# A graph-attention kernel: one fused operation for the mask add and the row maximum, four attention groups, and a reordered pipeline

## The diff under test

- VectorE makes, for each of the 12 heads, one `tensor_tensor_reduce` of 128 columns: it reads the scores and the mask, writes the negated sum (`neg_logits`) and gives the minimum of it, which is the negated maximum. The two separate steps are gone. `logits_ready` counts four groups of three heads for each graph.
- ScalarE's exponentials read `neg_logits` with scale -1.0. It makes 6 of 12 in the graph's own slot, where it made 5.
- TensorE issues all scores of a graph in one run at the head of the slot, the transposes of the probabilities after the second unit and not the third, and the attention product after waits for both halves of the transposed probabilities. The v projection of a graph comes one pair earlier, as the fourth unit of each slot.
- The bias of v is added where v is copied out of PSUM. GpSimd's `x_bv` addition is gone. The residual add stays on GpSimd and reads x.
- VectorE's order is new: the score step stands first in the slot, then normalization, the rounding of x and the scaling. The work behind the attention product is one slot nearer, and the pipeline drains in one pair less.
- The load of `bv_row` and `ident` follows those of xT and adj.

```diff
+            def scores(p, par, s):
+                if graph_exists(p, s, 2):
+                    pe.wait_ge(probsT_a, 2 * p + s - 1)
+                    pe.wait_ge(probsT_b, 2 * p + s - 1)
+                elif graph_exists(p, s, 1):
+                    pe.wait_ge(logits_ready, J * (2 * p + s))
+                for c in range(C):
                     if s == 0:
                         pe.wait_ge(qk_copied, 6 * p + 4 + c)
                     for j in range(J):
                         rows = slice(HD * j, HD * j + HD)
                         mm = pe.matmul(ps_score[:, j, c * N:(c + 1) * N], qT[par][rows, c, s * N:(s + 1) * N],
                                        kT[par][rows, c, s * N:(s + 1) * N], start=True, stop=True)
-                if chunks[-1] == C - 1:
-                    mm.then_inc(scores_done, 1)
-
...
@@ -241,12 +213,11 @@
                 mm.then_inc(att_done, 1)
 
             def turn_probs(p, s):
-
-                if graph_exists(p, s, 0):
-                    pe.wait_ge(logits_ready, 2 * p + s + 1)
                 for j in range(J):
+                    if graph_exists(p, s, 0):
+                        pe.wait_ge(logits_ready, J * (2 * p + s) + j + 1)
                     if j % (J // 2) == 0:
-                        pe.wait_ge(probs_ready, 4 * p + 2 * s - 1 + j // (J // 2))
+                        pe.wait_ge(probs_ready, 2 * (2 * p + s) - 1 + j // (J // 2))
                     for c in range(C):
                         mm = pe.transpose(ps_score[:, j, c * N:(c + 1) * N], probs[1 - s][:, j, c, :], ident[:])
                     if j == J // 2 - 1:
@@ -254,74 +225,89 @@
                 mm.then_inc(turned_b, 1)
 
             def attend(p, par, s):
-
                 pe.wait_ge(probsT_a, 2 * p + s)
+                pe.wait_ge(probsT_b, 2 * p + s)
+                pe.wait_ge(v_copied, 2 * p + s)
                 if graph_exists(p, s, 2):
                     pe.wait_ge(attT_copied, 2 * p + s - 1)
-                if s:
...
+            def project_qk(r, par, u, bank, first):
+
+                m = u % C
                 n = 0
                 for c in range(C):
-                    if isinstance(p, int) and p == 0:
-                        pe.wait_ge(w_ready, C * (u // 3) + c + 1)
-                    for w_half, x_half in passes:
-                        if u < 6:
-                            m = u % C
-                            mm = pe.matmul(ps_proj[:, u % 2, 0:W2], w_half[:, u // C, c, m * P:(m + 1) * P],
-                                           x_half[par][:, c, :], start=(n == 0), stop=(n == 3 * C - 1))
-                        else:
-                            mm = pe.matmul(ps_proj[:, u % 2, 0:D], x_half[par][:, c, (u - 6) * N:(u - 5) * N],
-                                           w_half[:, 2, c, :], start=(n == 0), stop=(n == 3 * C - 1))
...
             def slot(p, par, s):
-
                 if graph_exists(p, s, 0):
-                    scores(p, par, s, (0,))
+                    scores(p, par, s)
+                if isinstance(p, int) and p == 0 and s == 0:
+                    for g in range(2):
+                        pe.wait_ge(qk_copied, 5 + g)
+                        project_v(0, g, True)
                 unit(p, par, s, 0)
-                if graph_exists(p, s, 0):
-                    scores(p, par, s, (1, 2))
-                if graph_exists(p, s, 2):
-                    turn_back(p, par, s)
+                if graph_exists(p, s, 2):
+                    turn_back(p, s)
                 unit(p, par, s, 1)
-                unit(p, par, s, 2)
                 if graph_exists(p, s, 1):
                     turn_probs(p, s)
+                unit(p, par, s, 2)
                 unit(p, par, s, 3)
                 if graph_exists(p, s, 1):
                     attend(p, par, s)
...
+                b = 2 * p + s - back
+                if first == 0 and graph_exists(p, s, back + 2):
+                    act.wait_ge(turned_b, b - 1)
                 for i in range(first, last):
-                    if i == H // 2:
-                        act.wait_ge(max_ready, 4 * p + 2 * (s - back) + 2)
                     j, c = i // C, i % C
-                    e = act.activation(probs[t][:, j, c, :], logits[t][:, j, c, :], ACT.Exp,
-                                       bias=neg_max[t][:, i:i + 1],
+                    if c == 0:
+                        act.wait_ge(logits_ready, J * b + j + 1)
+                    e = act.activation(probs[t][:, j, c, :], neg_logits[t][:, j, c, :], ACT.Exp,
+                                       bias=neg_max[t][:, i:i + 1], scale=-1.0,
                                        accum_out=row_sum[(2 * par + s - back) % 4][:, j, c:c + 1])
                     if i in (H // 2 - 1, H - 1):
                         e.then_inc(probs_ready, 1)
...
+            def copy_unit(p, par, s, n):
+                if pair_exists(p + 1):
+                    copy_qk(p + 1, 1 - par, 3 * s + n, n % 2)
+
...
             def copy_attT(p, s):
 
-                act.wait_ge(attT_done, 2 * p + s)
-                if graph_exists(p, s, 3):
-                    act.wait_ge(att_done, 2 * p + s - 2)
-                act.copy(attT[1 - s][:].rearrange("p c n -> p (c n)"), ps_attT[:, 0:D]).then_inc(attT_copied, 1)
+                act.wait_ge(attT_done, 2 * p + s - 1)
+                if graph_exists(p, s, 4):
+                    act.wait_ge(att_done, 2 * p + s - 3)
+                act.copy(attT[s][:].rearrange("p c n -> p (c n)"), ps_attT[:, 0:D]).then_inc(attT_copied, 1)
 
             def slot(p, par, s):
-                units = ((2, 3, 4, 5) if s else (None, None, 0, 1)) if pair_exists(p + 1) else (None,) * 4
-
-                def copy_unit(n):
-                    if units[n] is not None:
-                        copy_qk(p + 1, 1 - par, units[n])
-
+                if graph_exists(p, s, 2):
+                    copy_attT(p, s)
                 if graph_exists(p, s, 1):
-                    exps(p, par, s, 1, 5, 8)
-                copy_unit(0)
+                    exps(p, par, s, 1, 6, 9)
+                copy_unit(p, par, s, 0)
                 if graph_exists(p, s, 1):
-                    exps(p, par, s, 1, 8, H)
-                copy_unit(1)
-                copy_unit(2)
+                    exps(p, par, s, 1, 9, H)
+                copy_unit(p, par, s, 1)
                 if graph_exists(p, s, 1):
                     copy_probsT(p, s)
                 if graph_exists(p, s, 0):
-                    exps(p, par, s, 0, 0, 2)
-                copy_unit(3)
+                    exps(p, par, s, 0, 0, 3)
+                copy_unit(p, par, s, 2)
                 if graph_exists(p, s, 0):
-                    exps(p, par, s, 0, 2, 3)
-                if graph_exists(p, s, 1):
-                    copy_attT(p, s)
-                if graph_exists(p, s, 0):
-                    exps(p, par, s, 0, 3, 5)
+                    exps(p, par, s, 0, 3, 6)
 
...
@@ -464,41 +439,36 @@
                 if s == 0:
                     dve.wait_ge(mask_ready, p + 1)
                 if graph_exists(p, s, 2):
-                    dve.wait_ge(probs_ready, 4 * p + 2 * s - 2)
-                of_graph = mask[par][:, s, :].unsqueeze(1).unsqueeze(1).broadcast_to([P, J, C, N])
-                dve.tensor_tensor(logits[s][:], ps_score[:, :, 0:D].rearrange("p j (c n) -> p j c n", c=C),
-                                  of_graph, ALU.add).then_inc(logits_ready, 1)
-
-            def make_max(p, s, half):
-
-                dve.wait_ge(logits_ready, 2 * p + s + 1)
-                rows = slice(half * J // 2, (half + 1) * J // 2)
-                dve.tensor_reduce(neg_max[s][:, half * H // 2:(half + 1) * H // 2],
-                                  logits[s][:, rows].rearrange("p j c n -> p (j c) n"), AX_X, ALU.max,
-                                  negate=True).then_inc(max_ready, 1)
+                    dve.wait_ge(probs_ready, 2 * b - 2)
+                dve.memset(gate[:], 0.0)
+                for j in range(J):
+                    for c in range(C):
+                        i = C * j + c
+                        t = dve.tensor_tensor_reduce(neg_logits[s][:, j, c, :], ps_score[:, j, c * N:(c + 1) * N],
+                                                     mask[par][:, s, :], -1.0, HUGE, ALU.add, ALU.min,
+                                                     neg_max[s][:, i:i + 1])
+                    t.then_inc(logits_ready, 1)
 
             def copy_probsT(p, s):
-
                 dve.wait_ge(turned_b, 2 * p + s)
-                if graph_exists(p, s, 3):
-                    dve.wait_ge(attT_done, 2 * p + s - 2)
                 dve.tensor_copy(probsT[1 - s][:, J // 2:J].rearrange("p j c n -> p j (c n)"),
                                 ps_score[:, J // 2:J, 0:D]).then_inc(probsT_b, 1)
 
-            def copy_v(p, par, g):
-                dve.wait_ge(proj_done, 8 * p + 7 + g)
-                if not isinstance(p, int) or p >= 2:
-                    dve.wait_ge(attT_done, 2 * p - 2)
```

(160 more changed lines are left out.)

107 lines of the change are left out of this document (47 added, 60 removed).

## The computation

```python
q, k, v = [split_heads(x @ W + b) for W, b in ((Wq, bq), (Wk, bk), (Wv, bv))]
scores  = q @ k.T / sqrt(32) + beta * adj         # adj is shared by the 12 heads
scores  = where(adj > 0, scores, -9e15)
out     = merge_heads(softmax(scores) @ v)
result  = layernorm(x + out)                      # over the 384 features
```

## Baseline

| | |
|---|---|
| median of three | 636.0 us (635.23 to 636.11) |
| profiled execution: span | 634.2 us |
| its own time beside the span | 634.2 us is the span; the timed executions stand in the row above |
| TensorE matmul busy | 583.5 us, 92% |
| VectorE busy | 549.5 us, 87% |
| ScalarE busy | 467.8 us, 74% |
| GpSimd busy | 176.7 us, 28% |
| chain of waits | TensorE 51%, VectorE 31%, issue 13% |
| TensorE's granted clock | nine tenths or more of full speed in the slices up to the last two |

### Its profile

The page is one execution under the profiler, slowest core; times in us unless marked ns, Lnnn a source line. Parts: engine busy times, 40 slices in busy tenths (PEclk is TensorE's granted clock), DMA queues, the critical chain, the costliest instruction groups (busy, mean ns, idle before and its releaser), DMA issues.

```text
span 634.2 us, 18239 instructions
## 1 busy us (share of the span) xinstructions
PE 583.5 (92%) x6336; PEld 525.1 (83%) x6336; DVE 549.5 (87%) x809; ACT 467.8 (74%) x1868; POOL 176.7 (28%) x233
## 2 busy tenths in 40 slices
PE   5899999999999999999999999999999999999983
PEld 5788888889888889888889888889888889888962
DVE  4878898998898998898998898998898998898884
ACT  4587778777778777778777778777778777778772
POOL 1103233133233133233133233133233133233233
PEclk9999999999999999999999999999999999999985
DMA  7300222210222210222210222210222220211101
GB/s 245 117 18 18 84 84 83 83 62 21 83 83 83 83 58 24 83 83 83 83 59 23 83 83 83 83 59 24 83 83 83 83 63 20 83 58 51 52 26 50
DMA packets 32415, 44.18 MB, mean 70 GB/s; under 512 B 2320, under 2 KB 28304, under 8 KB 32400
## 3 DMA queue, kind: packets, MB, share of 16 engines
q1 hardware_dynamic: 32304, 43.98, 21.7%
q0 software_dynamic: 96, 0.00, 0.0%
HBM read 31.40 MB, written 12.58 MB: 69 GB/s over the span
## 4 chain that ended last, share of the span: by engine, by line
PE 51%; DVE 31%; issue 13%; ACT 2%; DMA 1%; DVEq 1%; SPq 0%; POOL 0%; POOLq 0%
PE ps_proj L293 17%; PE ps_proj L290 11%; PE ps_score L251 8%; DVE logits L469 8%; DVE neg_max L476 8%; PE ps_attT L269 6%; PE ps_score L229 6%; DVE xT_hi L446 6%; DVE probsT L485 3%; PE ps_att L240 3%; DVE normed L518 2%; DVE mask_pos L455 1%; DVE inv_sum L498 1%; ACT probs L350 1%; DMA w_raw<-in_wk 1%
## 5 line engine op out<-in xcount | busy, mean ns | idle before, releaser
L350 ACT ACTIVATE probs<-logits,neg_max 128x128 f32<-128x128 f32 x768 | 298.9, 393 | 0.1
L290 PE MATMUL ps_proj<-xT_hi,w_hi 128*128 128x256 f32 x576 | 173.6, 301 | 6.5 <-DVE w_lo L438 5.8
L290 PE MATMUL ps_proj<-xT_hi,w_lo 128*128 128x256 f32 x576 | 162.6, 282 | 0.0
L290 PE MATMUL ps_proj<-xT_lo,w_hi 128*128 128x256 f32 x576 | 162.5, 282 | 0.0
L350 ACT ACTIVATION_READ_ACCUMULATOR probs<-logits,neg_max 128x1 f32 x768 | 146.7, 191 | 0.0
L251 PE MATMUL ps_score<-ident,probs 128*128 128x128 f32 x768 | 97.4, 277 | 33.0 <-DVE logits L469 30.6
L469 DVE TENSOR_TENSOR logits<-ps_score,mask 128x1536 f32<-128x1536 f32 x64 | 112.3, 1754 | 8.3 <-PE ps_score L229 7.8
L476 DVE TENSOR_REDUCE neg_max<-logits 128x6 f32<-128x768 f32 x128 | 119.0, 931 | 0.0
L290 PEld LDWEIGHTS ps_proj<-xT_hi,w_hi 128*128 128x128 f32 x576 | 109.2, 190 | 10.8 <-DVE xT_lo L448 5.7
L251 PEld LDWEIGHTS ps_score<-ident,probs 128*128 128x128 f32 x768 | 84.7, 141 | 39.7 <-issue 34.2
L595 POOL TENSOR_TENSOR var_eps<-mean_var,eps 128x1 f32<-128x1 f32 x64 | 12.1, 190 | 354.0 <-DVE mean_var L544 354.0
(11 more groups left out here) (36 smaller groups left out, 763.6 us busy)
## 6 DMA issues: line engine op xcount, KB each, us to landing
xT_raw<-in_xT SPq DMA_DIRECT2D x32, 384.0 KB, 3.7
x_nat<-in_x SPq DMA_DIRECT2D x32, 384.0 KB, 3.4
out<-normed SPq DMA_DIRECT2D x32, 384.0 KB, 2.7
adj_raw<-in_adj SPq DMA_DIRECT2D x32, 128.0 KB, 3.2
w_raw<-in_wq SPq DMA_DIRECT2D x3, 192.0 KB, 3.7
w_raw<-in_wk SPq DMA_DIRECT2D x3, 192.0 KB, 6.3
w_raw<-in_wv SPq DMA_DIRECT2D x3, 192.0 KB, 6.4
bv_row<-in_bv SPq DMA_DIRECT2D x1, 192.0 KB, 5.6
```

Of the source, the lines that this page charges most:

```text
L290: mm = pe.matmul(ps_proj[:, u % 2, 0:W2], w_half[:, u // C, c, m * P:(m + 1) * P], x_half[par][:, c, :], start=(n == 0), stop=(n == 3 * C ...
L350: e = act.activation(probs[t][:, j, c, :], logits[t][:, j, c, :], ACT.Exp, bias=neg_max[t][:, i:i + 1], accum_out=row_sum[(2 * par + s - b ...
```

## Expected

TensorE's busy 8.92 us a graph was the floor against 9.375 us; the 0.45 us gain less 0.12 us for new waits gave 0.33 x 64 = 21 us saved, with the drain 615 us, between 604 and 647 us.

## Timing with the edit

Faster: a run takes 11.3% less time than it did.

The kernel after takes 564.2 us (563.51 to 564.99, four runs) against 636.06 us: a ratio of 0.887, 95% interval 0.8858 to 0.8883, or 72 us less. The prediction said 615 us, between 604 and 647 us.

A forecast was written before the change was run, and what follows sets the result against it.

The forecast's parts named there:

- 21 us were forecast for the slots: Steady stretch: 0.33 us saved on each of 64 graphs, after keeping 0.12 us a graph for new waits.
- The floor of 8.92 us a graph: TensorE, steady stretch: busy 35.69 us over four graphs, taken as the least time since no matmul is taken away.
- The wait: TensorE before the transposes of the probabilities: 33.0 us over the span; removing it gains at most 0.45 us a graph.
- the 0.12 us kept for new waits: Allowance per graph for transposes one unit earlier and the attention product waiting for VectorE's half.
- The fused operation: VectorE's score step: 0.30 us a head, 3.6 us a graph, no gain in itself over the separate steps' 3.62 us.
- The rival: VectorE's score step: 0.39 us a head makes VectorE the limit, time near 658 us; chance of slower 0.24.
- The place of the rounding: VectorE's slot order: scores read ahead of the rounding of x help remove most of the wait; no separate size.
- GpSimd's addition of the bias: Removing GpSimd's 1.83 us addition, beside which a normalization took 1.35 us, helps bring VectorE below 8.4 us.
- The drain: End of the kernel: a drain one pair shorter may add 1 to 2 us of gain.

## Afterwards

### Why the prediction was wrong

The direction was right, the size was not: 21 us were forecast for the slots and 615 us in all, and the kernel took 564.2 us, far below the range's lower end of 604 us.

The main cause of the outcome is the order of the work. TensorE now makes all scores first in the slot and VectorE reads them first, so TensorE no longer waits in the steady stretch (busy 8.27 of 8.27 us), and its own runs are shorter because matmuls of one kind stand together and in an order that uses all four column groups in turn. A slot fell from 9.5 us, of which 1.18 us in every second slot was the wait (1.03 us idle, 0.15 us in which the last matmul ran out), to 8.28 us with TensorE busy throughout. Splitting the score run alone in the kernel after gave back 59 of the 72 us (622.9 us): of 0.97 us a slot, 0.60 us is a wait of the transposes for VectorE, which reads the scores one unit later, and 0.37 us are longer runs. Putting back the order of the attention product alone cost 15 us (579.1 us). Together these two account for about the whole gain. Point by point:

- **The floor of 8.92 us a graph was the failing step.** The prediction took the 8.92 us in which TensorE is busy for each graph as the least that a graph can take, because no matmul is taken away. But the matmuls overlap, and their order sets how much. The same 6336 matmuls were busy 583.5 us and are busy 538.8 us. In a slot, without the wait, TensorE went from (9.41 + 9.62 - 1.18)/2 = 8.92 us (by chance the forecast's number, which came from a window of 37.5 us that is a little less than four slots) to 8.28 us: 0.24 us from the attention product, whose heads now go through four column groups and not two in turn; 0.22 us from the scores in one run and not two; and 0.18 us from the units and transposes between them. The first of these terms is confirmed by the 15 us that the two-group order alone cost. The Trainium skill, TensorEngine Tiling (Array Packing), section Tiling Modes, says that different tiles can load weights and multiply in parallel, and that a change of the tiling mode drains the engine. The trace agrees with the first: the same 24 matmuls take 1.03 us when two tiles alternate and 0.79 us when four follow each other. It is in keeping with the second, 0.22 us more for the scores in two runs, but no run separates such a drain from what else a start of a run costs.
- **The wait was right in kind and too small in size.** I took 9.375 us a slot from a count of groups in 150 us; the timeline gives 9.41 and 9.62 us. The wait with the run-out is 1.18/2 = 0.59 us a slot, not 0.45 us, and all of it went; the 0.12 us kept for new waits was not needed. Idle time before the transposes is 1.6 us where it was 33.0 us.
- **The fused operation was priced too high.** A head was put at 0.30 us, and the rival put it at 0.39 us, from ScalarE's exponential with its row sum. It is 0.21 us, since the readout hides behind the next operation. Yet the price decided nothing in the new order: unfused, the kernel took 566.4 us. In the old order the fused operation alone, with its release of the transposes group by group, was worth 30 us (606.9 us), because there VectorE was the limit from the middle of one slot to the middle of the next. The rival's sum was also off: 4.7 us in place of 3.6 us makes VectorE 8.38 + 1.1 = 9.4 us a graph and not 9.7 us, so about 640 us and not 658 us.
- **The place of the rounding was half a reason.** The prediction expected help from scores read ahead of the rounding. Moved alone to the end of its slot in the kernel before, the rounding let the transposes go but saved only 9 us (627.3 us), since TensorE then waited for VectorE's scaling; there the rounding also took 3.03 us and not 2.32 us, beside GpSimd's addition.
- **GpSimd's addition of the bias bought nothing by itself.** The prediction counted its removal as help. VectorE's normalization did become shorter, 1.35 to 0.47 us in the slots in which they had met, but the kernel before without the addition took 636.1 us: the time turned into a wait for the v projection. What the prediction did not see is another meeting of the two engines: the rounding of x took 1.36 us beside GpSimd's residual add, directly ahead of the score step for which TensorE waited, and takes 0.50 us in the kernel after. That is 0.86 us a pair, against a wait of 1.18 us a pair; no run took this meeting away alone, so how much of the gain it is stays open.
- **The drain** was forecast to save 1 to 2 us, and the sum of 615 us left it out (636.0 - 21 is already 615). From the start of the last attention product to the end it is 8.8 us where it was 11.1 us. But the first attention product starts at 36.93 us where it started at 31.91 us. Of these 5.0 us, 3.5 us lie ahead of the first scores (18.91 against 15.37 us), where ScalarE waits 2.69 us for the load of a part of q's weights; this is the state of one execution and not the change, since the kernel after with only its attention order put back, whose start is the same, began the scores at 15.21 us and the first attention product at 33.22 us. The other 1.5 us come with the new order, whose first slot holds four projection units of the next pair where it held two. The ends of these two executions together cost 2.8 us.

The sum closes: between the first and the last attention product there are 63 slots in 553.35 - 36.93 = 516.4 us, against 623.10 - 31.91 = 591.2 us, which is 74.8 us less, and the ends give back 2.8 us: 72.0 us.

What stays open is the split of the last part. With the fused operation, both shorter runs and the bias in the copy, the kernel before took 595.3 us. The 31 us down to 564.2 us belong to the place of the transposes, the v projection spread over both slots, ScalarE's split of the exponentials, and VectorE's order (with where it meets GpSimd) together; these were not tried one by one.

### What to carry to other kernels

TensorE's busy time is no floor while the order of small matmuls can change: look at the start-to-start time of each run, and ask whether neighbours use different column groups and whether one run is cut in two. Put the step that frees a shared buffer first behind the run that fills it, on both engines, and judge every other move by which wait it creates. Where two engines are close to each other in load, time freed on one may only become a wait for the other: look on which stretch of the chain of waits it lies, and take a part away alone before you count it. And when an operation is moved, compare its duration before and after: it may have met, or left, another engine's work.

### What the runs showed of the hardware

- A fused two-input operation with a minimum out of PSUM costs 0.21 us for 128 columns from start to start (duration 286 ns), and its accumulator readout (83 ns) adds nothing. Twelve take 2.54 us; one plain add of 1536 columns takes 1.75 us. ScalarE's exponential with a row sum is 0.39 us for the same width.
- The heads of the attention product, each with weights 32 columns wide, take 0.79 us when four column groups follow each other and 1.03 us when two alternate, 24 matmuls each.
- VectorE and GpSimd stretch each other. The normalization is 477 ns in the kernel after, with nothing beside it, and up to 1434 ns before; the rounding of 768 columns is 0.50 us without GpSimd and 1.36 us beside its residual add; the low part of the rounding is 0.96 us, and 2.48 us beside GpSimd's 2.14 us addition. The add of the two mask parts went the other way, 426 to 656 ns, since it now meets the residual add. The Trainium skill, SBUF — State Buffer, section Who interferes with whom, says that only the port pair shared by VectorE and GpSimd causes contention, and that it is an exclusive lock. The trace agrees that VectorE is held back until GpSimd is done: the normalization that started at 299.06 us beside an addition lasting to 300.19 us ended at 300.41 us. The run without the bias addition shows that this need not cost the kernel anything.
